# Edge attention of a graph network on Trainium2: the edge features are laid into the key rows by ScalarE before a gather that adds

## The chip, the cores and the metric

The kernel runs on 1 core of one Trainium2 chip. The metric is the device time of one execution in microseconds, median of 3 runs.

## The reference, cut to what matters

The network has several layers; the change touches one loop of one of them, the edge attention of the second graph layer, over 200,000 edges (src, dst) sorted by dst, 6,250 nodes, 8 heads of 32 columns:

```
q = (xn @ Wq + bq).reshape(n, H, DH)
k = (xn @ Wk + bk).reshape(n, H, DH)
v = (xn @ Wv + bv).reshape(n, H, DH)
ep = ef @ We + be
scores = einsum('ehd,ehd->eh', q[dst], k[src] + ep[:, None, :]) * scale * ew[:, None]
attn = segment_softmax(scores, dst)
out = segment_sum(attn[:, :, None] * v[src], dst)
```

For every edge the key row of its source gets the edge's own 32 projected features `ep` added, the same 32 for each of the 8 heads; then it is multiplied with the query row of its target and summed per head. The value row of the source takes no addition.

## The kernel before, in words

`edges_phase` (line 2236) walks over groups of 16 blocks of 128 edges (`G1` = 16, `HG` = 8), `NGRP` = 102 groups, by a software pipeline: each engine runs a `body(g)` (a loop over i with two bodies, one for each parity of the group) that works on group g and, ahead of it, on m = g+1 and n = g+2. A row of the buffers `kv` has 8 places for the weights, then 256 value and 256 key columns. There are two groups' worth of `kv`: three quarters of it lie in `kept_XT`, one in `edge_rest`, so both names stand for the same work in the profile.

**POOL** (lines 2318 to 2325, `gathers`): for each of the 16 blocks one indirect DMA fetches 128 rows of 2 KB (value and key) from the table `ktable` by the column of indices `coli`. Every 4 gathers (a quarter q of the group) wait until the adds of the group two before are through with that buffer (`added`).

**SP** (lines 2341 to 2373): `loads(g+2)` waits until the queries of group g are made (`q_ready`, 8), loads the table of row offsets `areg`; waits until group g is scored (`scored`), loads `colf` and `coli`; reads an offset out of `areg` into a register and waits until the projection before is done (`projected`); then issues 16 loads of edge features `attr`, each with an offset from `areg` (line 2357). `loads_late(g+1)` follows: `creg` and 8 loads of masks. `attr` has a single buffer. SP does all this in order.

**PE** (`body`, line 2451) in order: turn(m,2) (transposes of the one-hot matrix M), add(g, 0 to 3) (4 pairs of a zero matmul, line 2447, and the sum into the PSUM accumulator, line 2448), queries(m,2) (line 2415), turn(m,3), add(g, 4 to 7), queries(m,3), add(g, 8 to 11), project(n) (16 rows of line 2395 in a profile for 8 matmuls, features times weights into PSUM `pep`; the first four wait for the first eight feature loads, the last four for all), turn(n,0), the transposed scores of m, turn(n,1), queries(n,0), the small matmul for the neighbours, add(g, 12 to 15), queries(n,1) in two halves with `turn_back(m)` between, and `scale_back(m)`. The first add of a body waits for `rescaled` (DVE, line 2638).

**DVE** (`body`, line 2645): weigh(g) (line 2643) in two halves around rescale(g) (lines 2632 to 2638); then for quarters q of m: `bias_keys` (line 2581: the addition of `pep`, waits for `gathered` and for `projected`), `times_query` (line 2588), `score` (line 2595; after q = 3 also line 2598, which signals `scored`); `one_hot` (line 2569) of n, segment scans and maxima of m, and `bias_keys` of quarters 0 and 1 of n.

**ACT** (`body`, line 2527): copies of transposed one-hots from PSUM (`evacuate`, line 2497), 16 copies of sums (`flush`, line 2525, 264 columns each), the exponentials. Add number k on PE waits for flushes 0 to k-1, so ACT may be one step behind PE.

```
def loads(g):
...
    q_ready.hold(sp, after(g, -2), 8)
...
    scored.hold(sp, after(g, -2), 1)
...
    aregs.hold(sp, g)
    for j in range(G1):
        c = load_row(nc, mybir.EngineType.SP, areg[0:1, b, j, 0:4], ATOP)[1]
        if j == 0:
            projected.hold(sp, after(g, -1), 1)
        sp.dma_start(attr[...], a["edge_attr"][bass.ds(c, 1)]...).then_inc(features[j // HG].sem, 16)
```

Of the kernel before, what the change touches and what calls it, by code (L numbers as in the profile page):

```python
# [24 lines left out]
ACT = mybir.ActivationFunctionType  # L25
AX = mybir.AxisListType

P = 128
# [1444 lines left out]
def after(turn, n):  # L1473
    return turn[0], turn[1] + n
# [761 lines left out]
def edges_phase(nc, k, a, tab, ktable, Q, acc):  # L2236
# [7 lines left out]
    with ExitStack() as es:  # L2244
# [28 lines left out]
        sel0 = s.sb("sel0", [P, H1])  # L2273
        sel15 = s.sb("sel15", [P, 1])
        zb = s.sb("zb", [P, VP], BF16)
        pacc = s.ps("pacc", [P, 3 * 512])
        pq = s.ps("pq", [P, 2, 512])
        pmt = s.ps("pmt", [P, 512])
# [10 lines left out]
        hot, biased, q_used, scored, near_ready, maxed, rescaled, weighted = (Count(s.sem(n), c) for n, c in (  # L2289
            ("hot", 2), ("biased", 4), ("q_used", 8), ("scored", 1), ("near_ready", 1), ("maxed", 1), ("rescaled", 2), ("weighted", 2)))  # L2290
        evacuated, firsts, exps, carried, p_ready, flushed = (Count(s.sem(n), c) for n, c in (
            ("evacuated", 4), ("firsts", 2), ("exps", 1), ("carried", 1), ("p_ready", 1), ("flushed", G1)))
# [7 lines left out]
        with nc.Block() as block:  # L2300
            @block.gpsimd
            def _(pool):
                nc.gpsimd.iota(iotai[:], pattern=[[1, P]], base=0, channel_multiplier=0).then_inc(made, 1)
                nc.gpsimd.memset(heads[:], 1.0).then_inc(made, 1)
                nc.gpsimd.memset(sel0[:], 0.0).then_inc(made, 1)
                nc.gpsimd.memset(zb[:], 0.0).then_inc(made, 1)
                nc.gpsimd.memset(D33[:], 0.0).then_inc(made, 1)
                nc.gpsimd.memset(we[:], 0.0).then_inc(made, 1)
                pool.wait_ge(made, 6)
                nc.gpsimd.affine_select(out=heads[:], in_=heads[:], compare_op=ALU.is_ge, fill=0.0, base=0,  # L2310
                                        pattern=[[-G1, H1], [0, G1]], channel_multiplier=1).then_inc(made, 1)
                nc.gpsimd.affine_select(out=sel0[:], in_=sel0[:], compare_op=ALU.not_equal, fill=1.0, base=0,
                                        pattern=[[-G1, H1]], channel_multiplier=1).then_inc(made, 1)
                pool.wait_ge(made, 8)
                nc.gpsimd.affine_select(out=heads[:], in_=heads[:], compare_op=ALU.is_ge, fill=0.0, base=G1 - 1,
                                        pattern=[[G1, H1], [0, G1]], channel_multiplier=-1).then_inc(made, 1)

                def gathers(g):
                    columns.hold(pool, g)
                    for n in range(G1):  # L2320
                        q, h = n // 4, n // HG
                        if n % 4 == 0:
                            added.hold(pool, after(g, -2), n + 4)
                        nc.gpsimd.indirect_dma_start(kv(g, h)[:, n % HG, H1:], None, ktable,  # L2324
                                                     bass.IndirectOffsetOnAxis(ap=coli[:, g[1] % 2, n:n + 1], axis=0)).then_inc(gathered[q].sem(g), 16)

                gathers((None, 0))
                gathers((None, 1))
                turns(pool, NGRP, lambda g: gathers(after(g, 2)))
                for q in range(4):  # L2330
                    gathered[q].wait(pool, (None, NGRP + 1))
# [50 lines left out]
            def _(pe):  # L2382
# [5 lines left out]
                    nc.tensor.matmul(pacc[:, b * 512:b * 512 + VP], zb[:, 0:P], zb[:], start=True, stop=False, skip_group_check=True)  # L2388

                def project(g):  # L2390
                    biased.wait(pe, after(g, -1), 4)
                    for j in range(G1 // 2):
                        if j % (HG // 2) == 0:
                            features[2 * j // HG].wait(pe, g, 16 * HG)
                        last = nc.tensor.matmul(pep[:, 2 * j * D1:2 * (j + 1) * D1], attr[:, j, :], we[:], start=True, stop=True)  # L2395
                    last.then_inc(projected.sem, 1)
# [54 lines left out]
                def body(g):  # L2451
                    m, n = after(g, 1), after(g, 2)
                    turn(m, 2)
                    add(g, 0, 4)
                    queries(m, 2)
                    turn(m, 3)
                    add(g, 4, HG)
                    queries(m, 3)
                    add(g, HG, HG + 4)
                    project(n)  # L2460
                    turn(n, 0)
                    turn_scores(m)
                    turn(n, 1)
                    queries(n, 0)
                    neighbours(m)
                    add(g, HG + 4, G1)
                    queries(n, 1, (0,))
                    turn_back(m)
                    queries(n, 1, (1,))
                    scale_back(m)  # L2470

                g0, g1 = (None, 0), (None, 1)
                project(g0)
                for q in range(4):
                    turn(g0, q)
                    queries(g0, q)
                project(g1)
                turn(g1, 0)
                turn_scores(g0)
                turn(g1, 1)  # L2480
# [7 lines left out]

            @block.scalar
            def _(act):  # L2490
                for x in (evacuated, firsts, exps, carried, p_ready, flushed):
                    x.open(act)

                def evacuate(g, q):
# [24 lines left out]
                def flush(g, n):  # L2519
# [4 lines left out]
                    added.wait(act, g, n)  # L2524
                    nc.scalar.activation(accf[:, bass.ds(r[3], VP)], pacc[:, bass.ds(r[2], VP)], ACT.Copy).then_inc(flushed.sem, 1)  # L2525

                def body(g):
                    m, n = after(g, 1), after(g, 2)
                    evacuate(m, 2)
                    for j in range(5):  # L2530
                        flush(g, j)
                    evacuate(m, 3)
                    for j in range(5, HG + 4):
                        flush(g, j)
                    evacuate(n, 0)
                    evacuate(n, 1)
                    for j in range(HG + 4, G1):
                        flush(g, j)
                    exponentials(m)

                for q in range(4):
                    evacuate((None, 0), q)
                evacuate((None, 1), 0)
                evacuate((None, 1), 1)
                exponentials((None, 0))
# [5 lines left out]

            @block.vector
            def _(dve):
                for x in (hot, biased, q_used, scored, near_ready, maxed, rescaled, weighted):
                    x.open(dve)
                chain = Chain(dve, order)
                chain.fresh()
# [25 lines left out]
                def times_query(g, q):  # L2583
# [61 lines left out]
                def body(g):  # L2645
# [4 lines left out]
                    weigh(g, 1)  # L2650
                    times_query(m, 1)
                    score(m, 1)
                    bias_keys(m, 2)
                    times_query(m, 2)
                    score(m, 2)
                    bias_keys(m, 3)
                    times_query(m, 3)
                    one_hot(n, 0)
                    score(m, 3)
                    bias_keys(n, 0)  # L2660
# [4 lines left out]
                    bias_keys(n, 1)  # L2665
                    one_hot(n, 1)

                g0, g1 = (None, 0), (None, 1)
                one_hot(g0, 0)
                one_hot(g0, 1)  # L2670
                for q in range(4):
                    bias_keys(g0, q)
                    times_query(g0, q)
                    score(g0, q)
                one_hot(g1, 0)
                bias_keys(g1, 0)
# [4 lines left out]
                bias_keys(g1, 1)  # L2681
                one_hot(g1, 1)
                turns(dve, NGRP, body)
                chain.fresh()
# [601 lines left out]
```

## Time and profile before

| | |
|---|---|
| median of 3 runs | 10168.55 us (10164.79 to 10170.84) |
| the profiled execution | 10180.69 us, span 10179.0 us, mean granted clock of TensorE 0.905 |
| busy over the span | PE 7918.5 us (78%), DVE 6548.1 (64%), POOL 3379.7 (33%), ACT 2422.1 (24%) |
| the edge loop | first weighing at 5579.9 us, last group's at 8685.1 us |
| DMA | mean 73 GB/s over the span |

The loop makes up some 31% of the span. Times are microseconds from the start of the span unless marked ns. A line of a timeline says start, duration, engine, source line, operation, output<-input, count, and in brackets how long the engine was idle before it and what released it. Line numbers are those of the kernel before. A matmul of 4-byte numbers stands as two rows.

### The profile page before, as it was taken

To read this page: it belongs to the slowest core of one execution; us is meant where nothing else is said; L and a number is where in the kernel's file an instruction comes from. 1 tells how busy PE (TensorE), PEld (TensorE's weight loads), DVE (VectorE), ACT (ScalarE), POOL (GpSimd) and SP (SyncE) were. 2 spreads that over 40 slices of the span, in tenths; PEclk is the share of its full clock that TensorE was granted. 3 is DMA by queue.
4 is the path that set the end of the run, shared out by engine and by line. 5 is a ranking of instruction groups with operands and counts; after the bars stand their busy time and mean duration, and the time that the engine had idled before them with its cause. 6 is when DMAs were issued, how large, how long until landed. Compare 5 with 4: busy or idle time off the path is not lost. (4 is left out here: it accounts for less than half of the span.)

```text
span 10179.0 us, 160491 instructions
## 1 busy us (share of the span) xinstructions
PE 7918.5 (78%) x46004; PEld 5622.9 (55%) x46004; DVE 6548.1 (64%) x10883; ACT 2422.1 (24%) x5055; POOL 3379.7 (33%) x2985
## 2 busy tenths in 40 slices
PE   3388669999999977678847888888888888596593
PEld 3144358888888845236634555555555555464362
DVE  5356547777778834887744888888888888513004
ACT  3034311111110012114421333333333333222120
POOL 0400025555555500000011555555565565100103
PEclk6699869999999988999978999999999999797797
DMA  1100011111111120000023555555555556301221
GB/s 52 31 3 0 0 31 26 30 26 27 29 26 27 22 51 27 19 0 0 0 83 103 162 161 161 163 163 162 161 163 162 160 163 160 71 9 58 66 82 59
DMA packets 517735, 738.41 MB, mean 73 GB/s; under 512 B 169973, under 2 KB 373735, under 8 KB 515739
## 3 DMA queue, kind: packets, MB, share of 16 engines
q0 software_dynamic: 177728, 476.09, 17.8%
q1 hardware_dynamic: 339931, 261.38, 9.0%
q8 instruction: 39, 0.64, 0.0%
q14 instruction: 37, 0.30, 0.0%
HBM read 656.63 MB, written 81.66 MB: 73 GB/s over the span
## 5 line engine op out<-in xcount | busy, mean ns | idle before, releaser
L2324 POOL DMA_INDIRECT kept_XT<-ktable,edge_coli x1248 | 1460.0, 1170 | 989.9 <-PE edge_pacc L2448 629.8
L1203 PE MATMUL gate_sums<-gate_pick,gate_wide 128*120 128x350 bf16 x9216 | 1406.6, 312 | 118.0 <-DVE gate_wide L1139 118.0
L1027 POOL DMA_INDIRECT gate_gs<-gate_stable,gate_idx x1024 | 1162.5, 1135 | 959.8 <-DVE gate_idx L1091 669.1
L1203 PEld LDWEIGHTS gate_sums<-gate_pick,gate_wide 128*120 128x120 bf16 x9216 | 1215.2, 133 | 286.6 <-issue 133.3
L2415 PE MATMUL edge_pq<-kept_X,edge_MT 128*128 x3312 | 928.7, 414 | 41.0 <-issue 32.8
L2448 PE MATMUL edge_pacc<-kept_XT,edge_M 128*128 128x264 f32 x2448 | 960.1, 481 | 0.0
L2525 ACT ACTIVATE sums_acc<-edge_pacc x1632 | 638.4, 391 | 1288.3 <-PE edge_pacc L2448 1258.2
L2415 PEld LDWEIGHTS edge_pq<-kept_X,edge_MT 128*128 128x128 f32 x3312 | 543.5, 195 | 399.7 <-issue 358.5
L2447 PE MATMUL edge_pacc<-edge_zb 128*128 128x264 bf16 x1632 | 500.1, 306 | 315.0 <-DVE edge_pacc L2638 298.4
L2447 PEld LDWEIGHTS edge_pacc<-edge_zb 128*128 128x128 bf16 x1632 | 164.4, 101 | 755.3 <-issue 751.6
L2324 POOL DMA_INDIRECT edge_rest<-ktable,edge_coli x416 | 443.3, 1066 | 305.6 <-PE edge_pacc L2448 190.5
L2588 DVE TENSOR_TENSOR kept_XT<-kept_XT,edge_pq 128x512 f32<-128x512 f32 x622 | 412.9, 684 | 201.9 <-PE edge_pq L2415 195.7
L2581 DVE TENSOR_TENSOR kept_XT<-kept_XT,edge_pep 128x1024 f32<-128x1024 f32 x312 | 381.1, 1222 | 186.6 <-PE edge_pep L2395 165.7
L322 PE MATMUL ln_pt<-kept_ident,ln_rows 128*128 128x128 f32 x686 | 158.5, 423 | 427.3 <-DVE ln_rows L253 370.5
L2448 PEld LDWEIGHTS edge_pacc<-kept_XT,edge_M 128*128 128x128 f32 x2448 | 438.2, 223 | 54.8 <-issue 21.9
L2497 ACT ACTIVATE edge_MT<-edge_pmt 128x512 f32<-128x512 f32 x414 | 247.3, 597 | 806.8 <-PE edge_pmt L2402 805.1
L1122 DVE TENSOR_SCALAR gate_pick<-gate_iota_lo,gate_lo 128x1050 bf16<-128x1050 f16 x1024 | 425.1, 490 | 0.9
L1139 DVE TENSOR_TENSOR gate_wide<-gate_hot,gate_m 128x960 bf16<-128x960 f32 x384 | 421.8, 1153 | 4.4
L2595 DVE TENSOR_REDUCE edge_S<-kept_XT 128x32 f32<-128x1024 f32 x311 | 379.5, 1220 | 16.1
L322 PEld LDWEIGHTS ln_pt<-kept_ident,ln_rows 128*128 128x128 f32 x686 | 139.6, 226 | 445.8 <-issue 445.8
L3039 DVE TENSOR_TENSOR kept_XT<-ex_py,ex_b 128x2048 f32<-128x2048 f32 x8 | 18.3, 2291 | 548.5 <-PE ex_py L3003 548.5
L2643 DVE TENSOR_TENSOR kept_XT<-kept_XT 128x2048 f32<-128x2048 f32 x153 | 351.6, 2298 | 0.0
(564 smaller groups left out, 14105.5 us busy)
## 6 DMA issues: line engine op xcount, KB each, us to landing
edge_attr<-in_edge_attr SPq DMA_DIRECT2D x1664, 32.0 KB
gate_row<-gate_rows SPq DMA_DIRECT2D x130, 256.0 KB
edge_mask<-step_mask SPq DMA_DIRECT2D x824, 28.2 KB
kept_XT<-ktable,edge_coli POOLq DMA_INDIRECT x1248, 3.6
gate_gs<-gate_stable,gate_idx POOLq DMA_INDIRECT x1024
kept_XT<-in_L_ffn_w SPq DMA_DIRECT2D x16, 1024.0 KB, 9.4
early_experts<-gate_y SPq DMA_DIRECT2D x49, 256.0 KB, 2.2
moe_ey<-early_experts SPq DMA_DIRECT2D x14, 896.0 KB, 6.1
```

The source lines that it names most:

```text
L1027: nc.gpsimd.indirect_dma_start(gs[:, g[1] % 2, u, :], None, stable, bass.IndirectOffsetOnAxis(ap=idx[:, g[1] % 2, u:u + 1], axis=0)).then_ ...
L1122: last = nc.vector.tensor_scalar(pick[:, g[1] % 2, u, :], iota_lo[:], steps(lo, g, 1, u), None, ALU.is_equal)
L1139: last = nc.vector.tensor_tensor(wide[:, b, r].rearrange("p u (h c) -> p u h c", c=MW), hot[:].unsqueeze(3).to_broadcast((P, U0, RH, MW)), ...
L1203: last = nc.tensor.matmul(sums[0:RW, c, 0:RB], wide[:, g[1] % 2, r, u, :], pick[:, g[1] % 2, u, c * RB:(c + 1) * RB], start=False, stop=False)
L2324: nc.gpsimd.indirect_dma_start(kv(g, h)[:, n % HG, H1:], None, ktable, bass.IndirectOffsetOnAxis(ap=coli[:, g[1] % 2, n:n + 1], axis=0)).t ...
L2415: last = nc.tensor.matmul(pq[:, m, j % 2 * D:(j % 2 + 1) * D], MT[:, q % 2, j, :], qf[:, bass.ds(r[0], D)], start=True, stop=True)
L2447: nc.tensor.matmul(pacc[:, bass.ds(r[1], VP)], zb[:, 0:P], zb[:], start=True, stop=False, skip_group_check=True)
L2448: nc.tensor.matmul(pacc[:, bass.ds(r[0], VP)], M[:, g[1] % 2, n, :], kv(g, h)[:, j, 0:VP], start=False, stop=False, skip_group_check=True) ...
L2525: nc.scalar.activation(accf[:, bass.ds(r[3], VP)], pacc[:, bass.ds(r[2], VP)], ACT.Copy).then_inc(flushed.sem, 1)
L2581: nc.vector.tensor_tensor(k4, k4, ep.unsqueeze(2).to_broadcast((P, 4, H1, D1)), ALU.add).then_inc(biased.sem, 1)
L2588: nc.vector.tensor_tensor(k2, k2, pq[:, m].rearrange("p (j c) -> p j c", c=D), ALU.mult).then_inc(q_used.sem, 1)
L2595: chain(nc.vector.tensor_reduce(S[:, b, :, 4 * q:4 * q + 4].rearrange("p h j -> p j h"), key_rows(g, q).rearrange("p j (h c) -> p j h c", ...
```

## The change

The addition on DVE (`bias_keys`) and its signal `biased` are gone. ACT gets `lay(g, q)`: it copies the projected features of four blocks from PSUM `pep`, repeated over 8 heads, into the key columns of the buffer, and zeros into the value columns, two activations of 128x1024. It does so for the four quarters of group n in `body(g)`, each once the adds of g have released the quarter. The gathers wait for `laid` (the laying of their quarter) where they waited for `added`, and carry `compute_op=ALU.add`: the fetched row is added to what lies in the destination. `times_query` waits for `gathered`. On PE project(n) moves from behind add(g, 8 to 11) to behind turn(m,2), the first operation of the body, and waits for all 8 signals of `laid` of m where it waited for `biased`. Ahead of the loop project(g1) moves from behind the queries of g0 to right behind project(g0). SP's queue is unchanged.

```diff
                     for n in range(G1):
                         q, h = n // 4, n // HG
                         if n % 4 == 0:
-                            added.hold(pool, after(g, -2), n + 4)
+                            laid.hold(pool, g, 2 * q + 2)
                         nc.gpsimd.indirect_dma_start(kv(g, h)[:, n % HG, H1:], None, ktable,
-                                                     bass.IndirectOffsetOnAxis(ap=coli[:, g[1] % 2, n:n + 1], axis=0)).then_inc(gathered[q].sem(g), 16)
+                                                     bass.IndirectOffsetOnAxis(ap=coli[:, g[1] % 2, n:n + 1], axis=0), compute_op=ALU.add).then_inc(gathered[q].sem(g), 16)
...
                 def project(g):
-                    biased.wait(pe, after(g, -1), 4)
+                    laid.wait(pe, after(g, -1), 8)
...
                 def body(g):
                     m, n = after(g, 1), after(g, 2)
                     turn(m, 2)
+                    project(n)
                     add(g, 0, 4)
                     queries(m, 2)
                     turn(m, 3)
                     add(g, 4, HG)
                     queries(m, 3)
                     add(g, HG, HG + 4)
-                    project(n)
                     turn(n, 0)
...
                 project(g0)
+                project(g1)
                 for q in range(4):
                     turn(g0, q)
                     queries(g0, q)
-                project(g1)
...
+                def lay(g, q):
+                    projected.wait(act, g, 1)
+                    added.wait(act, after(g, -2), 4 * q + 4)
+                    j = 4 * (q % 2)
+                    rows = kv(g, q // 2)[:, j:j + 4]
+                    ep = pep[:, 4 * q * D1:4 * (q + 1) * D1].rearrange("p (j c) -> p j c", c=D1)
+                    nc.scalar.activation(rows[:, :, VP:].rearrange("p j (h c) -> p j h c", c=D1), ep.unsqueeze(2).to_broadcast((P, 4, H1, D1)),
+                                         ACT.Copy).then_inc(laid.sem, 1)
+                    nc.scalar.activation(rows[:, :, H1:VP], zf[:].unsqueeze(2).to_broadcast((P, 4, D)), ACT.Copy).then_inc(laid.sem, 1)
+
                 def body(g):
                     m, n = after(g, 1), after(g, 2)
                     evacuate(m, 2)
                     for j in range(5):
                         flush(g, j)
+                    lay(n, 0)
                     evacuate(m, 3)
-                    for j in range(5, HG + 4):
+                    for j in range(5, HG + 1):
+                        flush(g, j)
+                    lay(n, 1)
+                    for j in range(HG + 1, HG + 4):
                         flush(g, j)
                     evacuate(n, 0)
                     evacuate(n, 1)
-                    for j in range(HG + 4, G1):
+                    flush(g, HG + 4)
+                    lay(n, 2)
+                    for j in range(HG + 5, G1):
                         flush(g, j)
                     exponentials(m)
-
+                    lay(n, 3)
...
-                def bias_keys(g, q):
-                    gathered[q].wait(dve, g)
-                    if q == 0:
-                        projected.wait(dve, g, 1)
-                    k4 = key_rows(g, q).rearrange("p j (h c) -> p j h c", c=D1)
-                    ep = pep[:, 4 * q * D1:4 * (q + 1) * D1].rearrange("p (j c) -> p j c", c=D1)
-                    nc.vector.tensor_tensor(k4, k4, ep.unsqueeze(2).to_broadcast((P, 4, H1, D1)), ALU.add).then_inc(biased.sem, 1)
-
                 def times_query(g, q):
-                    biased.wait(dve, g, q + 1)
+                    gathered[q].wait(dve, g)
```

## Rows read from the trace of the kernel before

**Rows 1.** The edge loop: span; busy of PE, weights, DVE, ACT, POOL; clock, DMA share, GB/s

```profile
5600.00:8680.00 3080.00, 2619.62 (x11831) 1679.55 (x11830) 2567.92 (x3608) 966.61 (x2505) 1839.64 (x1604) 0.94 0.59 162
```

**Rows 2.** One line of DVE: count, ns min/median/max, first and last start

```profile
L2643 DVE TENSOR_TENSOR kept_XT<-kept_XT x153: 2279/2284/2353, 5579.9 to 8685.1; 128x2048 f32<-128x2048 f32 x153
```

**Rows 3.** Who waited for whom, 5600 to 8680 us: total, times, longest

```profile
PE edge_pacc L2447 <- DVE edge_pacc L2638: 293.3, 100, 3.0
DVE kept_XT L2581 <- PE edge_pep L2395: 142.9, 100, 1.4
```

**Rows 4.** Timeline of PE and DVE over one body and the next

```profile
7008.49 2.32 PE L2415 MATMUL edge_pq<-kept_X,edge_MT 128*128 x8
7013.64 1.89 PE L2395 MATMUL edge_pep<-edge_we,edge_attr 128*128 128x64 f32 x16
7013.84 0.29 DVE L2598 TENSOR_TENSOR edge_S<-edge_S,edge_colf 128x128 f32<-128x128 f32 x1
...
7026.31 0.66 PE L2402 MATMUL edge_pmt<-kept_ident,edge_M 128*128 128x128 f32 x4
7029.81 0.28 PE L2447 MATMUL edge_pacc<-edge_zb 128*128 128x264 bf16 x1 [2.84 <-DVE edge_pacc L2638]
...
7033.88 1.97 PE L2415 MATMUL edge_pq<-kept_X,edge_MT 128*128 x8
...
7039.13 2.32 PE L2415 MATMUL edge_pq<-kept_X,edge_MT 128*128 x8
```

**Rows 5.** Timeline of SP's queue in the same body

```profile
7011.09 0.24 SPq L2345 DMA_DIRECT2D edge_areg<-step_areg  x1
...
7014.82 0.39 SPq L2351 DMA_DIRECT2D edge_coli<-step_coli  x1
7016.13 15.04 SPq L2357 DMA_DIRECT2D edge_attr<-in_edge_attr  x16
```

**Rows 6.** Start of the loop: SP's first two feature loads

```profile
5523.45 15.04 SPq L2357 DMA_DIRECT2D edge_attr<-in_edge_attr  x16
...
5546.48 15.78 SPq L2357 DMA_DIRECT2D edge_attr<-in_edge_attr  x16
```

**Rows 7.** Start of the loop: PE's halves of projections, last queries of group 0, first add

```profile
5541.48 1.97 PE L2395 MATMUL edge_pep<-edge_we,edge_attr 128*128 128x64 f32 x8 [5.47 <-DMA edge_attr<-in_edge_attr]
...
5557.15 2.21 PE L2415 MATMUL edge_pq<-kept_X,edge_MT 128*128 x8 [0.76 <-ACT edge_MT L2497]
...
5565.66 1.97 PE L2395 MATMUL edge_pep<-edge_we,edge_attr 128*128 128x64 f32 x8 [4.59 <-DMA edge_attr<-in_edge_attr]
...
5583.99 0.40 PE L2447 MATMUL edge_pacc<-edge_zb 128*128 128x264 bf16 x1 [2.25 <-DVE edge_pacc L2638]
```

**Rows 8.** Stretches after a wait of PE, columns as in rows 1 (clock third from last)

```profile
5565.70:5568.00 2.30, 2.30 (x11) 2.30 (x12) 0.26 (x1) 0.00 (x0) 1.38 (x2) 0.50 0.83 227
5568.00:5573.00 5.00, 4.33 (x15) 3.30 (x14) 2.85 (x6) 2.54 (x4) 0.00 (x0) 0.50 0.33 90
...
7030.60:7033.90 3.30, 3.30 (x11) 2.20 (x11) 3.27 (x4) 1.17 (x3) 1.91 (x1) 0.50 0.43 124
```

**Rows 9.** The addition on DVE: count, ns min/median/max, first and last start

```profile
L2581 DVE TENSOR_TENSOR kept_XT<-kept_XT,edge_pep x312: 1220/1222/1223, 5543.6 to 8713.5; 128x1024 f32<-128x1024 f32 x156
```

**Rows 10.** Groups by line and shape, 5200 to 8700 us: busy, mean ns, idle before

```profile
L2525 ACT ACTIVATE sums_acc<-edge_pacc x1625 | 635.7, 391 | 1281.7 <-PE edge_pacc L2448 1251.5 <-ACT sums_acc L2525 13.8 <-issue 1.0
...
L2497 ACT ACTIVATE edge_MT<-edge_pmt 128x512 f32<-128x512 f32 x412 | 246.1, 597 | 803.5 <-PE edge_pmt L2402 801.8 <-PE edge_pq L2415 1.7
```

**Rows 11.** POOL's gathers: count, ns min/median/max, first and last start

```profile
L2324 POOL DMA_INDIRECT kept_XT<-ktable,edge_coli x1248: 940/946/3076, 5524.4 to 8703.3; - x179
```

**Rows 12.** DMA, 5600 to 8680 us: queue's share of 16 engines; a gather's us to landing

```profile
q0 software_dynamic: 128142, 420.00, 48.2%
q1 hardware_dynamic: 183055, 78.22, 10.6%
...
kept_XT<-ktable,edge_coli POOLq DMA_INDIRECT x1204, 3.6
```

More of the change, by code:

```diff
@@ L2275, in edges_phase @@
         zb = s.sb("zb", [P, VP], BF16)
+        zf = s.sb("zf", [P, 1])
         pacc = s.ps("pacc", [P, 3 * 512])
@@ L2288, in edges_phase @@
         features = [Count(s.sem(f"features{h}"), 16 * HG) for h in range(2)]
[L2289 to L2292, printed above, removed]
+        hot, q_used, scored, near_ready, maxed, rescaled, weighted = (Count(s.sem(n), c) for n, c in (
+            ("hot", 2), ("q_used", 8), ("scored", 1), ("near_ready", 1), ("maxed", 1), ("rescaled", 2), ("weighted", 2)))
+        evacuated, firsts, exps, carried, p_ready, flushed, laid = (Count(s.sem(n), c) for n, c in (
+            ("evacuated", 4), ("firsts", 2), ("exps", 1), ("carried", 1), ("p_ready", 1), ("flushed", G1), ("laid", 8)))
         projected, turned, q_ready, s_turned, near_done, p_turned, alphas, added = (Count(s.sem(n), c) for n, c in (
@@ L2305, in _ @@
                 nc.gpsimd.memset(sel0[:], 0.0).then_inc(made, 1)
-                nc.gpsimd.memset(zb[:], 0.0).then_inc(made, 1)
+                nc.gpsimd.memset(zb[:], 0.0)
+                nc.gpsimd.memset(zf[:], 0.0).then_inc(made, 1)
                 nc.gpsimd.memset(D33[:], 0.0).then_inc(made, 1)
@@ L2490, in _ @@
             def _(act):
-                for x in (evacuated, firsts, exps, carried, p_ready, flushed):
+                for x in (evacuated, firsts, exps, carried, p_ready, flushed, laid):
                     x.open(act)
@@ L2536, in body @@
                     evacuate(n, 1)
-                    for j in range(HG + 4, G1):
+                    flush(g, HG + 4)
+                    lay(n, 2)
+                    for j in range(HG + 5, G1):
                         flush(g, j)
                     exponentials(m)
+                    lay(n, 3)
+                act.wait_ge(made, 10)
+                for q in range(4):
+                    lay((None, 0), q)
                 for q in range(4):
                     evacuate((None, 0), q)
+                for q in range(4):
+                    lay((None, 1), q)
                 evacuate((None, 1), 0)
@@ L2553, in _ @@
             def _(dve):
-                for x in (hot, biased, q_used, scored, near_ready, maxed, rescaled, weighted):
+                for x in (hot, q_used, scored, near_ready, maxed, rescaled, weighted):
                     x.open(dve)
@@ L2573, in key_rows, with times_query @@
                     return kv(g, q // 2)[:, 4 * (q % 2):4 * (q % 2) + 4, VP:]
-                def bias_keys(g, q):
+                def times_query(g, q):
                     gathered[q].wait(dve, g)
-                    if q == 0:
-                        projected.wait(dve, g, 1)
-                    k4 = key_rows(g, q).rearrange("p j (h c) -> p j h c", c=D1)
-                    ep = pep[:, 4 * q * D1:4 * (q + 1) * D1].rearrange("p (j c) -> p j c", c=D1)
-                    nc.vector.tensor_tensor(k4, k4, ep.unsqueeze(2).to_broadcast((P, 4, H1, D1)), ALU.add).then_inc(biased.sem, 1)
-                def times_query(g, q):
-                    biased.wait(dve, g, q + 1)
                     for m in range(2):
@@ L2652, in body @@
                     score(m, 1)
-                    bias_keys(m, 2)
                     times_query(m, 2)
                     score(m, 2)
-                    bias_keys(m, 3)
                     times_query(m, 3)
@@ L2659, in body @@
                     score(m, 3)
-                    bias_keys(n, 0)
                     segments(m)
@@ L2664, in body @@
                     maxima(m)
-                    bias_keys(n, 1)
                     one_hot(n, 1)
@@ L2671, in _ @@
                 for q in range(4):
-                    bias_keys(g0, q)
                     times_query(g0, q)
@@ L2675, in _ @@
                 one_hot(g1, 0)
-                bias_keys(g1, 0)
                 segments(g0)
@@ L2680, in _ @@
                 maxima(g0)
-                bias_keys(g1, 1)
                 one_hot(g1, 1)
```

## The prediction

> **What bounds the kernel now.** The change touches only the edge loop, so I first look for its period. The weighing on DVE runs twice in a body; its first of the 102 bodies and the last body's stand 3105.2 us apart [rows 2], over 101 periods: 30.74 us each. In the loop PE is busy 85% of the time, DVE 83%, POOL 60%, ACT 31%, the 16 DMA engines 59% [rows 1]: PE and DVE are both near full and hand work to each other. The list of waits says how: once per body PE waits 2.9 us for DVE's rescaling before its first add (293.3 us in 100 times), and DVE waits 1.4 us for the projection that it adds (142.9 in 100) [rows 3]. The wait costs PE more than itself: after it the granted clock is 0.50, the 1.2 GHz level, for 3.3 us [rows 8], so the four first adds take 4.07 us (7029.81 to 7033.88) [rows 4].
>
> The view that decides is SP's queue, though it bounds nothing today. Within a body: the queries of (m,3) end at 7010.81, group m is scored at 7014.13 (both ends from [rows 4]), SP issues its index loads, and the feature loads of the next group start at 7016.13 and take 15.04 us to issue, to 7031.17 [rows 5]. They feed the projection of the next body. What they need to land is seen at the loop's start, where PE did wait for them: issue over at 5538.49, PE goes at 5541.48, 3.0 us later; the second time 5562.26 and 5565.66, 3.4 us [rows 6, 7]. So the features are there at 7031.17 + 3.2 = 7034.4. This body's projection starts at 7013.64 [rows 4], the next one period later at 7044.4: 10 us of slack.
>
> **The change part by part.** *DVE.* Four additions of 1.222 us go per body [rows 9], 4.9 us, and the 1.4 us wait with them. By itself that would bring the rescaling forward and take PE's wait away.
>
> *PE's order.* project(n) moves from 7013.64 + 30.74 = 7044.4 in the next body to behind turn(m,2), which ends at 7026.97 [rows 4]: 17.4 us earlier. The slack was 10 us. PE is in order, so the adds stand behind it: the projection waits some 7.4 us for the features, and the wait closes a ring, as the next feature loads wait for `scored`, which follows queries (m,3), which stand behind this projection. SP's order is not changed. I add the ring up from `scored` to `scored`:
> 1. `scored` to the first feature load: 7014.13 to 7016.13, 2.0 us [rows 4, 5]. It is index loads and a register read; `projected`, also waited for there, had ended 0.6 us before the load and is now long past, so at best a few tenths go.
> 2. Issue of 16 loads: 15.04 us (15.78 the other time) [rows 5, 6].
> 3. Landing: 3.0 to 3.4, I take 3.2 [rows 6, 7]. With heavier DMA traffic it can be more.
> 4. Second half of the projection. PE has idled about 5 us between the halves, as at the start, and the rows there read 1.97 us per half [rows 7] at the clock of 0.50 [rows 8]; the whole takes 1.89 in steady state [rows 4]. So 1.97, at least 0.95.
> 5. First add to the end of queries (m,3): 7029.81 to 7041.45, 11.64 us [rows 4]. The clock stayed at 0.50 through 5573.0, 7.3 us after the projection's restart at the loop's start [rows 8]; here that covers all four adds and a bit of the queries, so I take 12.1. At full clock it would be some 10.0: the slow 3.3 us would shrink to half.
> 6. ACT between. lay(n,0) stands between flush 4 and evacuate(m,3), which queries (m,3) and later adds need. A copy costs 391 ns for 264 columns and 597 for 512 [rows 10], 0.83 ns a column more: 1.02 us for 1024, 2.05 for the pair. PE has queries, a transpose and two adds (3.9 us) to do before it needs flush 5, which comes about 4.1 to 4.4 after add 3: 0.5 us, between 0 and 2.5 if the repeated reading is slower.
> 7. End of queries (m,3) to `scored`: 7010.81 to 7014.13, 3.3 us, DVE's last product, a one-hot and the scoring, unchanged [rows 4].
>
> The sum is 2.0 + 15.0 + 3.2 + 2.0 + 12.1 + 0.5 + 3.3 = 38.1 us; by the low ends 34.2, by high ones (issue 15.8, landing 5, clock slow throughout 13.5, ACT 2.5) 44. I take 38.1: **+7.3 us on each of 101 periods, +741 us.** It agrees with slack against shift (7.4).
>
> *Start.* project(g1) now precedes the turning of g0: it ends at 5567.63, where the queries of g0 then begin instead of at 5543.45; they take until 5559.36 today [rows 7], 15.9 us, so until 5583.5. From there 2.4 (no one-hot) + 2.0 + 15.0 + 3.2 + 2.0 to the first add: 5608 against 5583.99 [rows 7], +24. *End.* The last four gathers wait for the last laying: +4.
>
> *ACT.* Eight copies of 1.02 us make 8.2; with 9.65 now (31% of 30.74) 17.8 of 38.1. The other layings fall beside PE's queries, or into its wait for the features; at nothing for that cover; without it lay(n,2) and lay(n,3) would cost PE about 0.5 us each. PE's new wait for `laid`: the last laying ends some 2.2 us behind the exponentials, about 0.5 us after turn(m,2), 7 us before the features come.
>
> *POOL.* 16 gathers of 0.946 us [rows 11] with 0.3 between them take 20 us. They start a laying later, but each quarter is used half a body after it is issued and DVE now idles while PE waits: a landing of 3.6 us [rows 12] may double at no cost. The memset and the dropped semaphore cost nothing, under the wait for the first features. What an adding gather costs POOL or the engines no row shows. Bounds: the plain gather below (a gain is excluded, as it moves no fewer bytes), above three times it, one pass each for reading both operands and for writing. I take twice, hidden as shown next.
>
> *DMA engines.* Gathers hold 48.2% of them, 14.8 us per body, the rest 10.6%, 3.3 us [rows 12]. Times 1, 2, 3 the sum is 18.1, 32.9, 47.7 us. Up to a factor of 2.35 it stays under 38.1 and costs nothing.
>
> Sum: 741 + 24 + 4 = 769 us on the profiled 10180.69, 10950; the median of the runs is 12 us (0.1%) below that execution, so 10938. I say **10935**.
>
> **The rivals.** *The adding gathers bound it (slower still).* From a factor of 2.35 on the engines, or from 2.38 us per gather on POOL (38.1 / 16), gathers set the pace. For it: some gathers already last 3.08 us [rows 11], so POOL can be held up. Against: the engines are 41% free [rows 1], and a third pass need not take the same queue. At a factor of 2.6, 41.8 us: +1120, about 11300; at 3, 11900.
>
> *The features are in time (faster).* The place is SP's queue. If an issue took under 0.48 us instead of 0.94, the ring would shorten by over 7.3 us and the freed DVE time would count: the wait of 2.9 and about 1.6 us of slow clock go, 26.3 us, -450 us, 9720. Against it: 15.04 us stand in every body, and nothing in SP's program moved; I see no mechanism.
>
> *The same, with the engines bound at twice.* There the period is 32.9 us, +220 us, 10390: the gain on DVE is gone again. The Trainium skill (Collectives: The Full Stack, "The bandwidth ceiling: the fold count and why AG ≠ RS ≠ AR") says that a transfer that adds reads two sources over the same read ring, and moves at half the rate of a copy. By that rule the changed loop could not run under 32.9 us even if no feature were late; no trace here shows it yet. My sum stays as it is, since 32.9 is under 38.1.
>
> **How the numbers follow.** Late features 0.78; gathers as the bound 0.12; features in time and engines bound 0.03; features in time and faster 0.05; near no change 0.02. A difference under 0.2% (20 us) can't be told from none here. So faster 0.05, same 0.02, slower 0.93. The range takes landing, clock and ACT near their ends, 35.2 to 43 us, and the nearer part of the first rival: 10630 to 11400.
>
> **What would show it.** In the changed profile: PE's longest wait is on the features (DMA `edge_attr`) at line 2395, 5 to 9 us once per body in one or two pieces; the wait for line 2638 is gone; SP no longer waits for PE at the feature loads but its 15.04 us run end to end with 2.0 + 3.3 before; period 38; clock 0.50 through the first adds; DVE busy about 54%. Wrong if the waits on the features are small; if POOL's instruction is over 2.3 us or q0's share over 80%, the first rival; if DVE waits for `ktable` rows, the landing of gathers is what I missed.

## The result, and the profile after

The changed kernel takes 11359.17 us (median of 4 runs, 11349.36 to 11368.87) against 10169.69 (4 runs, 10164.79 to 10179.2): ratio 1.1168, 95% interval 1.1149 to 1.1188. It is slower by 1190 us. The forecast was 10935 with a range of 10630 to 11400: the sign and the mechanism came as told, the size is 1.55 times the 765 us forecast. One run below, of the kernel with plain gathers and the laying cut to one column, took 13014 us at a granted clock of 0.62 where its other three had 0.88, and is left out of that kernel's figures.

The page of the changed kernel, busy time of each engine and its share of the span:

```profile
PE 8174.3 (72%) x46004; PEld 5739.0 (50%) x46004; DVE 6082.0 (54%) x10469; ACT 3185.0 (28%) x5887; POOL 4388.3 (39%) x2986
```

DVE does 466 us less than before, ACT 763 more, POOL 1009 more. The weighing on DVE again gives the period (count, ns min/median/max, first and last start; beside [rows 2]):

```profile
L2659 DVE TENSOR_TENSOR kept_XT<-kept_XT x153: 2280/2292/2294, 5597.9 to 9843.5; 128x2048 f32<-128x2048 f32 x153
```

4245.6 us over 101 periods: 42.04 us each, where before had 30.74. That is 11.30 x 101 = 1141 of the 1188 us between the two spans. The loop's start gives 25 (its first weighing comes 90 us after the last operation ahead of the loop, 65 before) and its end 14 (from the last weighing to the first operation behind the loop it takes 88 us, 74 before). The remaining 8 us lie outside the loop; the stretch behind it took between 1417 and 1436 us in the profiles of all the kernels here, without any order by the change.

The list of waits in the loop, 5700 to 9700 us, so about 95 bodies (total, times, longest), beside [rows 3]:

```profile
DVE kept_XT L2604 <- PE edge_pq L2417: 980.9, 376, 14.2
PEld edge_pep L2397 <- DMA edge_attr<-in_edge_attr: 931.4, 188, 9.9
PE edge_pep L2397 <- DMA edge_attr<-in_edge_attr: 894.2, 187, 9.7
POOL kept_XT L2326 <- ACT kept_XT L2537: 879.9, 110, 13.5
...
PEld edge_pq L2417 <- issue: 607.3, 1363, 1.2
...
DVE kept_XT L2604 <- DMA kept_XT<-ktable,edge_coli: 8.4, 5, 2.0
```

The reader is to see three things. PE's wait for the rescaling is not in the list any more, and in its place PE waits 9.4 us per body for the features, in two pieces (187 waits, two per body). DVE, POOL and ACT wait for PE or for what hangs on it: their waits are longer in sum, but they are effects. And DVE all but never waits for a gather: the rows that the adding gathers bring are in time.

One turn of the ring, from the timelines of SP, PE and DVE (beside [rows 4, 5]):

```profile
7430.95 0.24 SPq L2347 DMA_DIRECT2D edge_areg<-step_areg  x1
7434.25 0.35 SPq L2351 DMA_DIRECT2D edge_colf<-step_colf  x1
7434.70 0.38 SPq L2353 DMA_DIRECT2D edge_coli<-step_coli  x1
7436.31 17.26 SPq L2359 DMA_DIRECT2D edge_attr<-in_edge_attr  x16
```

```profile
7448.26 1.10 PE L2397 MATMUL edge_pep<-edge_we,edge_attr 128*128 128x64 f32 x8 [1.27 <-DMA edge_attr<-in_edge_attr]
7457.02 1.97 PE L2397 MATMUL edge_pep<-edge_we,edge_attr 128*128 128x64 f32 x8 [7.65 <-DMA edge_attr<-in_edge_attr]
...
7462.66 2.32 PE L2417 MATMUL edge_pq<-kept_X,edge_MT 128*128 x8
...
7468.24 0.69 PE L2417 MATMUL edge_pq<-kept_X,edge_MT 128*128 x2
7469.42 2.00 PE L2417 MATMUL edge_pq<-kept_X,edge_MT 128*128 x6 [0.49 <-issue]
```

```profile
7433.71 0.29 DVE L2614 TENSOR_TENSOR edge_S<-edge_S,edge_colf 128x128 f32<-128x128 f32 x1
...
7474.45 0.29 DVE L2614 TENSOR_TENSOR edge_S<-edge_S,edge_colf 128x128 f32<-128x128 f32 x1
```

Group m is scored at 7434.00; the feature loads start at 7436.31 (2.3) and are issued by 7453.57 (17.3); PE's second half of the projection starts at 7457.02 (3.45 us of landing); the queries of (m,3) end at 7471.42, and the next group is scored at 7474.74 (17.7). The ring closes in 40.7 us; over 48 bodies its mean is 42.05, in the same four terms 2.3, 18.5, 3.5 and 17.7.

The gathers of the changed kernel: on POOL (ns min/median/max), and the queues' share of the 16 engines and the us to landing (beside [rows 11, 12]):

```profile
L2326 POOL DMA_INDIRECT kept_XT<-ktable,edge_coli x1248: 1540/1549/3663, 5537.5 to 9878.6; - x179
```

```profile
q0 software_dynamic: 219166, 399.08, 67.4%
q1 hardware_dynamic: 173660, 74.29, 8.4%
...
kept_XT<-ktable,edge_coli POOLq DMA_INDIRECT x1148, 5.4
```

An adding gather takes POOL 1549 ns for 946, lands in 5.4 us for 3.6, and the gathers of a body hold the engines 67.4% of 42.04 = 28.3 us for 14.8: a factor of 1.91. The Trainium skill (Collectives: The Full Stack, "The bandwidth ceiling: the fold count and why AG ≠ RS ≠ AR") says of ReduceScatter, a collective that adds, that it reads two sources over the same read ring and so moves at half the rate of the copying AllGather; the trace's 1.91 for a gather is near that factor. The second read as the cause is not shown here. What the trace does show is more packets: a body moves the same 4.19 MB before and after, but in 2304 packets of this queue for 1279. The rows go as packets of 2048 bytes at 219 ns in the mean, where plain gathers have packets of 4096 bytes, two rows, at 229 ns. The 28.3 us stay under the body's 42.04, as the sum had it.

The granted clock around the restart of PE one body earlier, which follows a wait of 7.4 us for the features (same columns as [rows 1]):

```profile
7417.00:7420.00 3.00, 3.00 (x11) 2.17 (x11) 0.00 (x0) 0.39 (x1) 0.28 (x1) 0.50 1.05 184
7420.50:7430.00 9.50, 8.36 (x35) 4.54 (x34) 3.28 (x4) 6.72 (x12) 4.63 (x3) 1.00 0.31 42
```

It is at its lower level, 1.2 GHz, through two adds and a half, then full. The prediction had it low over four.

### The profile page after: what moved, and what is told of

Read it like the earlier page. It is cut to its first block and busy times, and to the rows that moved or that the text cites. A ratio compares the mean times of both kernels' runs of the same rounds, so it can differ in the third digit from the quotient of the medians.

```text
span 11367.2 us, 160964 instructions
## 1 busy us (share of the span) xinstructions
PE 8174.3 (72%) x46004; PEld 5739.0 (50%) x46004; DVE 6082.0 (54%) x10469; ACT 3185.0 (28%) x5887; POOL 4388.3 (39%) x2986
## 5 line engine op out<-in xcount | busy, mean ns | idle before, releaser
L2326 POOL DMA_INDIRECT kept_XT<-ktable,edge_coli x1248 | 2123.7, 1702 | 1321.0 <-ACT kept_XT L2537 973.8
L2417 PE MATMUL edge_pq<-kept_X,edge_MT 128*128 x3312 | 1031.8, 425 | 199.1 <-issue 178.1
L2397 PE MATMUL edge_pep<-edge_we,edge_attr 128*128 128x64 f32 x1664 | 337.1, 369 | 995.7 <-DMA edge_attr<-in_edge_attr 994.7
L2417 PEld LDWEIGHTS edge_pq<-kept_X,edge_MT 128*128 128x128 f32 x3312 | 519.1, 192 | 683.0 <-issue 663.8
L2326 POOL DMA_INDIRECT edge_rest<-ktable,edge_coli x416 | 788.1, 1895 | 151.0 <-issue 143.7
L2397 PEld LDWEIGHTS edge_pep<-edge_we,edge_attr 128*128 128x128 f32 x1664 | 301.7, 272 | 1036.5 <-DMA edge_attr<-in_edge_attr 1009.0
L2604 DVE TENSOR_TENSOR edge_rest<-edge_rest,edge_pq 128x512 f32<-128x512 f32 x204 | 140.3, 688 | 782.5 <-PE edge_pq L2417 782.5
## 6 DMA issues: line engine op xcount, KB each, us to landing
edge_mask<-step_mask SPq DMA_DIRECT2D x824, 28.2 KB, 3.4
```

The source lines that it names most:

```text
L2417: last = nc.tensor.matmul(pq[:, m, j % 2 * D:(j % 2 + 1) * D], MT[:, q % 2, j, :], qf[:, bass.ds(r[0], D)], start=True, stop=True)
```

## The experiments

Theory A: the projection now stands ahead of its features, a ring closes over SP's feature loads, and the adding gathers only lengthen it. Rival B: the adding gathers themselves set the pace. All ratios are against the kernel before, run on the same chip in the same rounds.

### Plain gathers in the changed kernel

```diff
-    ..., axis=0), compute_op=ALU.add).then_inc(gathered[q].sem(g), 16)
+    ..., axis=0)).then_inc(gathered[q].sem(g), 16)
```

> The changed kernel with the compute_op of the gathers taken away: rows overwrite what ScalarE laid, so the addition of the features is left out. The changed kernel's period is 41.0 us where the prediction summed 38.1; the excess stands in the issue of the 16 feature loads (17.26 us for 15.04) and in gaps of PE inside the queries. Theory A (the adding gathers only disturb the ring that runs over SP's feature loads): issue back to 15.0, gaps gone, period 38.0 to 38.5, time 10930 to 10980. Rival B (the adding gathers, through POOL or the DMA engines, set the pace): the period falls to about 31, time about 10200. Rival C (ScalarE's laying makes the excess): 41, 11360.

Measured: 10826.48 us, ratio 1.064 (1.0622 to 1.0657), period 36.76. The ring, as above, from SP and PE:

```profile
7421.70 15.06 SPq L2359 DMA_DIRECT2D edge_attr<-in_edge_attr  x16
```

```profile
7439.41 1.97 PE L2397 MATMUL edge_pep<-edge_we,edge_attr 128*128 128x64 f32 x8 [6.39 <-DMA edge_attr<-in_edge_attr]
```

Issue is 15.06 us again, landing 2.65 here. Over 54 bodies: 2.0 + 15.05 + 2.8 + 16.9 = 36.8. Rival B falls: without a single adding gather the period is still 6.0 us over that of before, and PE waits about 8 us per body for features. Theory A holds in kind, with the period 1.2 to 1.7 under its own estimate. Of the changed kernel's excess 5.3 us per body are the adding gathers' work, and 3.5 of them stand in the issue of the feature loads alone.

### The projection later in PE's body

```diff
                     turn(m, 2)
-                    project(n)
                     add(g, 0, 4)
                     queries(m, 2)
                     turn(m, 3)
+                    project(n)
                     add(g, 4, HG)
```

> The changed kernel with project(n) moved down in PE's body, from behind turn(m,2) to behind turn(m,3), so that adds 0 to 3, queries (m,2) and a transpose no longer stand behind the wait for the features. Theory A (ring over the feature loads): the ring loses those 6.5 us, period 34.5, at least 32.2 (what 16 adding gathers take on POOL), time 10500 to 10650. Rival B (adding gathers set the pace): no change, 11360. Rival D (the work ahead of the wait only moves the idle time, the ring being closed by another wait): less than half of the 6.5 comes back, over 11000.

Measured: 10790.31 us, ratio 1.061 (1.0593 to 1.0628), period 36.19. Of the 6.5 us taken out of the ring 5.85 came back, so the place of the projection in PE's order is what the ring runs through; rivals B and D fall. The absolute value missed (34.5 expected). I had started from one turn of 41.0 where the mean is 42.0, which makes 35.5. For the rest the ring is no longer alone: PE waits 0.9 us per body for the features, where it was 9.4, and again 1.8 for the rescaling (first line below: total, times, longest over 83 bodies), and another wait comes up:

```profile
PE edge_pacc L2449 <- DVE edge_pacc L2654: 151.7, 77, 2.4
```

```profile
7430.68 0.28 PE L2449 MATMUL edge_pacc<-edge_zb 128*128 128x264 bf16 x1 [1.62 <-ACT sums_acc L2527]
```

ACT's lay(n,0) stands ahead of flush 5 and now waits for the later projection, and an add waits for that flush.

### Features early

SP gets a table of offsets of its own, so that its feature loads need not wait for PE's queries nor for the scores:

```diff
                 def loads(g):
...
+                    sp.dma_start(freg[:, b], rows).then_inc(fregs.sem(g), 16)
+                    fregs.hold(sp, g)
+                    for j in range(G1):
+                        c = load_row(..., freg[0:1, b, j, 0:4], ATOP)[1]
+                        if j == 0:
+                            projected.hold(sp, after(g, -1), 1)
+                        sp.dma_start(attr[...], a["edge_attr"][bass.ds(c, 1)]...)
                     q_ready.hold(sp, after(g, -2), 8)
                     sp.dma_start(areg[:, b], ...).then_inc(aregs.sem(g), 16)
                     scored.hold(sp, after(g, -2), 1)
...
-                    aregs.hold(sp, g)
-                    for j in range(G1):
-                        c = load_row(..., areg[0:1, b, j, 0:4], ATOP)[1]
-                        ...
```

> The changed kernel with offsets of their own for SP (one more small table load), so that the 16 feature loads of a group stand ahead of the waits for queries and scores in SP's queue and are issued half a body earlier. Theory A: the wait for the features goes (under 1 us per body); what is left is bound by POOL, where 16 adding gathers take 27.4 us of busy time and 4.8 between them, 32.2, so the period is 32 to 33.5, time 10320 to 10480: still slower than before. Rival E (with the features in time the freed DVE counts): 26 to 28, 9700 to 9900. Rival B: 41, 11360.

Measured: 10450.07 us, ratio 1.0277 (1.0259 to 1.0294), period 33.16. The wait for the features is gone but for one at the start. The whole loop (columns as in [rows 1]) and two of its waits:

```profile
5700.00:8700.00 3000.00, 2447.77 (x10691) 1417.73 (x10691) 1893.05 (x2893) 1544.96 (x2990) 2548.91 (x1448) 1.00 0.94 150
```

```profile
DVE kept_XT L2607 <- DMA kept_XT<-ktable,edge_coli: 388.0, 119, 6.3
POOL kept_XT L2328 <- issue: 323.6, 1062, 0.4
```

POOL is busy 28.2 us of 33.16, and with the 0.3 us between 16 gathers it is never free; the DMA engines stand at 94%. DVE now waits for gathered rows. This is the third case of the prediction, features in time and the engines bound, which gave 32.9. POOL and the DMA engines reach their end together, and no run parts the two. So the late features were 8.9 us per body (42.04 to 33.16), and even without them the change would have been 2.8% slower.

### Features early, plain gathers

Both edits together; the addition of the features is left out here too.

> As the kernel with early features, and with plain gathers, which leaves out the addition of the features. With neither the late features nor the dear gathers the schedule itself shows: if the DVE time is worth what the prediction's third case says, period 26 to 28, time 9700 to 9900; if ScalarE's laying or the flushes behind it bind, 29 to 31, 10000 to 10200. The difference to the kernel with early features is the price of adding: 4 to 6 us per body by theory A.

Measured: 9849.51 us, ratio 0.9686 (0.967 to 0.9702), period 27.22.

```profile
5700.00:8300.00 2600.00, 2457.22 (x11312) 1493.07 (x11310) 2035.30 (x3066) 1633.84 (x3164) 1815.06 (x1535) 1.00 0.63 183
```

PE is busy 94.5% at full clock: what the change was able to free shows only here, where neither of its two prices is paid. The gathers' adding is worth 5.94 us per body (33.16 to 27.22), expected were 4 to 6.

### Fixed offsets for the feature loads

```diff
-                        c = load_row(nc, mybir.EngineType.SP, areg[0:1, b, j, 0:4], ATOP)[1]
...
-                        sp.dma_start(attr[...], a["edge_attr"][bass.ds(c, 1)]...)
+                        sp.dma_start(attr[...], a["edge_attr"][j:j + 1]...)
```

> The changed kernel, its 16 feature loads per group with fixed offsets instead of offsets read into a register (every group gets the features of the first 16 blocks; choosing the right ones is left out). It asks what made the issue of the 16 loads 17.3 us where the prediction had 15.04. Theory F (the time goes into reading a register from SBUF ahead of every load, and such reads are slower while adding gathers run; the loads' own 0.47 us stands unchanged in all traces): issue 8 to 9 us, the ring 8 to 9 us shorter, so the period falls to what the gathers allow, 33, time 10430 to 10550, near the kernel with early features. Rival G (the DMA queue holds SP back): issue stays over 14 us, time over 11000.

Measured: 10512.2 us (2 runs), ratio 1.033 (1.0311 to 1.0349), period 33.89.

```profile
7405.42 10.17 SPq L2358 DMA_DIRECT2D edge_attr<-in_edge_attr  x16
```

The issue falls to 10.2 us, 8.3 under the mean of the changed kernel, and with it goes the wait for the features. Two of the waits, 5700 to 8700 us, some 88 bodies:

```profile
DVE kept_XT L2603 <- DMA kept_XT<-ktable,edge_coli: 145.7, 37, 5.2
...
PE edge_pep L2396 <- DMA edge_attr<-in_edge_attr: 26.2, 39, 1.7
```

PE waits 0.3 us per body for features (9.4 in the changed kernel), and DVE now waits for gathered rows. The period fell by 8.15, to within 0.8 us of the kernel with early features: a shorter issue opens the ring, and the gathers set the pace again. That confirms the ring from a third side; that the 8.15 is so near to the 8.3 proves nothing, as another bound ended the fall. Of theory F it shows that without reading the offsets the stretch between two loads falls from 0.69 us (median) to 0.04. The issue was not 8 to 9 us, as a load with a fixed offset takes 0.60 us itself, more than the 0.468 of one with a register; what such a load takes beside plain gathers was not run. Rival G, the DMA queue holding SP back at over 14 us, falls.

### The kernel before with its projection four adds earlier

```diff
-                    add(g, HG, HG + 4)
                     project(n)
+                    add(g, HG, HG + 4)
                     turn(n, 0)
```

> The kernel before with project(n) moved up in PE's body by four adds, ahead of add(g, 8 to 11), 2.9 us earlier; nothing else. The features had 10 us of slack, so by theory A nothing waits for them, and DVE's wait of 1.4 us for the projection goes. If that wait is on the critical path, -1.4 us per body, time 10020 to 10060; if only covered time, no change, 10150 to 10190. By a rival in which any earlier projection is late, slower.

Measured: 10175.51 us (11 runs), ratio 1.0 (0.9991 to 1.0009), period 30.74. Moving the projection 2.9 us costs nothing, as it uses up a part of the 10 us of slack, which moving it 17.4 us overran. DVE's wait of 1.4 us for the projection went, and nothing came of it: DVE waits for the scores' transpose, and longer for queries (250.6 us for 188.0), instead. From the waits of this kernel, 5600 to 8680 us:

```profile
PE edge_pacc L2447 <- DVE edge_pacc L2638: 292.7, 100, 3.0
...
DVE kept_XT L2588 <- PE edge_pq L2415: 250.6, 302, 1.5
...
DVE edge_seg L2605 <- PE edge_pb L2421: 72.5, 99, 0.8
```

PE's wait for the rescaling is what it was (293.3 in [rows 3]).

### Half the gathers adding

From the kernel with early features: quarters 0 and 1 with plain gathers and the addition on DVE, quarters 2 and 3 laid and added.

```diff
+                def copy(g):
+                    projected.wait(act, g, 1)
+                    biased.wait(act, after(g, -2), 2)
+                    nc.scalar.activation(epk[:, g[1] % 2], pep[:, 0:256], ACT.Copy).then_inc(copied.sem, 1)
...
-                    lay(n, 0)
+                    copy(n)
                     evacuate(m, 3)
...
+                    bias_keys(n, 0)
                     segments(m)
```

> Early features; quarters 0 and 1 of a group go by plain gathers with the addition on DVE (out of an SBUF copy of their projected features that ScalarE makes), quarters 2 and 3 by laying and adding gathers. POOL then takes about 8 x 1.25 + 8 x 1.85 = 25 us and some 3 of hold-ups, DVE two additions of 1.22 more than with adding gathers alone (19.9 + 2.4 = 22.3 us), PE about 26. Theory A: no engine over 28, period 28 to 29.5, time 9900 to 10050, faster than before. If adding gathers disturb register reads on PE as in the changed kernel, 30 to 31, 10150.

Measured: 10236.57 us, ratio 1.0061 (1.0046 to 1.0076), period 31.01: over both ends of what I had expected. No engine is full, but one stands still in mid-body:

```profile
7410.74 1.40 DVE L2627 TENSOR_TENSOR edge_rest<-edge_rest,edge_pq 128x512 f32<-128x512 f32 x2 [4.51 <-DMA edge_rest<-ktable,edge_coli]
```

The last quarter is laid at the end of a body and its four adding gathers come in too late for DVE's use of it, 3.8 us of wait per body. The count of engine time was right and the latency of the last quarter was left out. That this wait is the whole of the miss is argued, not shown: the expectation's own other case, PE held up before its loads, gave 30 to 31, and PE's weight loads for queries do stand 5.5 us per body behind "issue" here.

### DVE adds, from a copy, in the changed kernel's order

Early features and early projection kept; all gathers plain; the four additions back on DVE, out of a copy of the 512 projected columns that ScalarE makes into SBUF. Against the kernel before, beside the edits shown above:

```diff
-                    biased.wait(pe, after(g, -1), 4)
+                    copied.wait(pe, after(g, -1), 1)
...
+                    nc.scalar.activation(epk[:, g[1] % 2], pep[:], ACT.Copy).then_inc(copied.sem, 1)
...
-                    ep = pep[:, 4 * q * D1:4 * (q + 1) * D1]...
+                    ep = epk[:, g[1] % 2, 4 * q * D1:4 * (q + 1) * D1]...
```

> Early features and the early projection kept, all gathers plain, all four additions back on DVE, out of an SBUF copy that ScalarE makes of the projected features (one copy of 512 columns per group). It keeps the order of the changed kernel and drops its dear part. DVE is busy 25.6 us per body, PE 26, POOL 22. Theory A (price of the change = late features + adding gathers, its order itself is good): 28 to 29.5, time 9900 to 10050. Rival H (the gain of the kernel with plain gathers and early features, 27.2 us, was wholly the DVE time freed): 30.7, 10170.

Measured: 9991.19 us, ratio 0.9821 (0.9806 to 0.9836), period 28.60. **This version computes the whole result and takes less time than both kernels**, by 1.8% (interval 1.6 to 1.9) and 12%.

```profile
5700.00:8400.00 2700.00, 2449.05 (x11161) 1515.90 (x11160) 2413.60 (x3410) 956.73 (x2459) 1828.21 (x1514) 0.98 0.62 174
```

PE is busy 91% at a clock of 0.98 and DVE 89%, POOL and the DMA engines have room again. The four additions, 4.9 us of DVE, cost 1.4 us per body here (27.22 to 28.60). Most of them lie beside PE's work.

### The laying cut to one column

```diff
-                    nc.scalar.activation(rows[:, :, VP:]..., ep.unsqueeze(2).to_broadcast((P, 4, H1, D1)), ACT.Copy).then_inc(laid.sem, 1)
-                    nc.scalar.activation(rows[:, :, H1:VP], zf[:].unsqueeze(2).to_broadcast((P, 4, D)), ACT.Copy).then_inc(laid.sem, 1)
+                    nc.scalar.activation(rows[:, 0, VP:VP + 1], ep[:, 0, 0:1], ACT.Copy).then_inc(laid.sem, 1)
+                    nc.scalar.activation(rows[:, 0, H1:H1 + 1], zf[:], ACT.Copy).then_inc(laid.sem, 1)
```

> The changed kernel with plain gathers and with each laying cut to one column (the signals stay, the copies' work goes; adding and laying the features is left out). It measures term 6 of the prediction's ring, ScalarE's laying between flush 4 and evacuate(m,3), 0.5 us. Theory A: period 36.76 less 0.3 to 0.6, time 10770 to 10810 against 10826 of the kernel with plain gathers. If the laying is fully covered: 10826. If it costs all of its 2 us: 10620.

> The same cut in the kernel with early features and plain gathers (period 27.2 us, PE busy 91%). Theory A: the eight copies of 1.02 us lie beside PE's queries, the time is within 30 us of 9850. If ScalarE's order holds up the flushes and with them the adds, 26 to 26.7, 9720 to 9800.

Measured: 10810.61 us (3 runs, ratio 1.0621, 1.0599 to 1.0642) against 10826.48 with the laying, period 36.70 for 36.76; and 9840.76 (ratio 0.9667, 0.9651 to 0.9683) against 9849.51, period 27.13 for 27.22. The intervals overlap: eight copies, 8.3 us of ScalarE per body, cost about 0.1 us by the periods, less than the 0.3 to 0.6 expected of the first, and rival C of the plain gathers falls. Both versions have plain gathers. In the changed kernel itself the cost was not taken out; there all of PE's waits for ScalarE's copies come to 0.16 us per body.

## Why the prediction was right, and where its size was off

The periods form a chain from before to after, each link a run:

| from | to | period, us | step |
|---|---|---|---|
| before | DVE adds from a copy | 30.74 to 28.60 | -2.14: early features, projection first, features copied (no run parts the three) |
| | no addition (early, plain) | 28.60 to 27.22 | -1.38: additions off DVE, laying on ScalarE |
| | early features, adding | 27.22 to 33.16 | +5.94: the gathers add |
| | the changed kernel | 33.16 to 42.04 | +8.88: the features are late |

*The ring.* The prediction said that project(n) goes ahead of its features, and that the wait closes a ring through SP. Four runs bear it out. Moving the projection gives back 5.85 of the 6.5 us it takes out; early features and a shorter issue open the ring, and the period falls to what the gathers allow, 33.2 and 33.9; plain gathers do not remove it.

*The terms*, measured over the changed kernel: `scored` to the first load 2.3 (said 2.0); landing 3.5 (3.2); second half, adds, queries and scoring 17.7 (17.9, its parts 2.0 + 12.1 + 0.5 + 3.3). **The term that was off is the second, the issue of the 16 loads: 18.5 us, from 17.1 to 20.1 over 53 bodies, where I took 15.04 and allowed 15.8.** It makes 3.5 of the 3.9 us between 42.04 and 38.1. I had priced the adding gathers by what they take of POOL and of the engines, and found both under 38.1; that they would lengthen another queue's work inside the ring was nowhere in the sum. The whole of what they do to the ring is larger, 5.3 us (36.76 to 42.04): with plain gathers the ring is 1.3 us shorter than my 38.1, its landing 2.8 for 3.2 and its last part 16.9 for 17.9. So terms taken too large hid a part of what was left out.

*ScalarE's 0.5 us* was about 0.1 with plain gathers, and PE's waits for ScalarE in the changed kernel are 0.16. *The clock's* share was too large: the low stretch covered two and a half adds, not four, and gaps in PE's queries of (m,3), which take 3.2 us for 2.3, made up for it. Two errors that cancel in the 17.7, by luck. *Start and end* were +28 together and came to 39 (25 and 14).

*The rivals.* The first, gathers as the bound from a factor of 2.35 on the engines or 2.38 us each on POOL, did not happen: 1.91, and 32.9 us of POOL's time in 42.04 (28.1 busy and 16 times 0.3 between gathers). The 2.38 was itself too high, as 38.1 / 16 leaves out these 0.3; the bound is 2.08. The upper part of the range rested on this rival, and on a ring of up to 43 us by landing, clock and ScalarE near their ends. The ring did reach 42.04, but none of the three brought it there; the issue did, for which the high sum had 15.8. That the time lies inside the range is in that part luck. The third case, 32.9 us with the features in time, came out in the run with early features at 33.16. The second, faster, needs plain gathers as well: 27.22 against the 26.3 said.

*Signs in the profile.* The wait of PE on the features is there, 9.4 us per body instead of 5 to 9, in two pieces; the wait for line 2638 is gone; DVE is at 50% in the loop, not 54%.

## What to carry to other kernels

An operation moved up in an in-order engine's program takes its wait with it, and everything behind it then stands behind that wait: find the transfer that feeds it, read when that lands, and compare with the new place before counting what the move frees. If the transfer's issue depends on work behind the moved operation, the lateness is paid in every turn, and a microsecond more of the issuing queue is a microsecond more of the turn, until something else sets the pace. An addition done by a transfer is not free because it leaves VectorE: here taking it off VectorE saved 1.4 us of period per group and doing it in the gathers cost 5.9, with the features in time.

## What the runs showed of the hardware

- A gather of 128 rows of 2 KB that adds costs POOL 1549 ns for 946, the engines 1.9 times as much, and lands in 5.4 us for 3.6. It moves one row per packet (2048 bytes, 219 ns) where a plain one moves two (4096 bytes, 229 ns).
- Beside adding gathers SP needs 18.5 us for 16 loads whose offsets it reads from SBUF, with nearly the same 18.5 and 18.7 in two other kernels with 16 of them per group, 16.4 with 8, and 15.05 in all with none. The load itself stands at 468 ns (median) throughout, so the stretch lies between the loads, where the offset is read: 0.50 us before, 0.69 after (medians), and 0.04 with fixed offsets. PE shows the like: its loads of weights for queries, which need an offset each, stood 6.4 us per body behind "issue" in the changed kernel and 3.9 with plain gathers. That it is the read from SBUF that waits is argued from this, not shown.
